# Moving the value projections of one half of a self attention from the end of an MLP to the head of the attention's lead-in, and loading its first stacks four heads at a time

### What is the reference?

```python
x = x + gelu(layernorm(x) @ W1 + b1) @ W2 + b2            # MLP of layer 0, on all 1,024 tokens
h = layernorm(x)
q, k, v = h @ wq.T + bq, h @ wk.T + bk, h @ wv.T + bv     # 16 heads of 16
scores = einsum('bhqd,bhkd->bhqk', q, k) * 16 ** -0.5
x = x + einsum('bhqk,bhkd->bhqd', softmax(scores), v) @ wo.T + bo
```

### What does the change do?

TensorE no longer makes the first half's values in turns 14 and 15. The first pair of tiles follows the second product of turn 14, in bank 2, just ahead of step -9; the second pair follows the second product of turn 15, in bank 3, ahead of step -8. ScalarE copies them after it has loaded the table for the exponent; GpSimd adds their bias at step -5 and no longer ahead of the lead-in. The first stacks (8 heads of keys, 8 of queries) are loaded in two times four heads, five issues each, the stores of items 6 and 7 behind both; unit 0 waits for the first four heads only, unit 1 for the others. The three warming matmuls after step -8 go.

```diff
+        second = stage(k_second=48, q_second=32)
...
+                if (c, q) == (0, 1):
+                    join(pe, second, "k_second q_second")
...
-            keys1(0, 4, 0)
-            queries1(0, 0)
+            sp_stored(sp, 4)
+            sp_load_k(sp, STK[:, 0], k1_parts[0], kst[0][0]["stk0_0"].sem, 0, QUAD)
+            sp_stored(sp, 5)
+            sp_load_q(sp, QS[:, 0], q1_parts, qst[0][0]["qstk0_0"].sem, 0)
+            sp_load_k(sp, STK[:, 0], k1_parts[0], second["k_second"].sem, QUAD, QUAD)
+            sp_load_q(sp, QS[:, 0], q1_parts, second["q_second"].sem, 1)
             sp_store(sp, (6, 7))
...
-                if i >= 14:
-
-                    pe.wait_ge(*it["res"].at(i - 7))
-                    pe_values(pe, 0, i - 14, i - 14)
             pe_m2(pe, F0, NC * HB - 2, TPC)
-
-            join(pe, vj[0], "vcopied")
+            pe.wait_ge(*F0["gelu"].at(NC * HB - 1))
+            pe_values(pe, 0, 0, 2)
+
+            pe.wait_ge(*it["res"].at(8))
             for s in EARLY1:
                 pe_self_step(pe, s)
             pe_m2(pe, F0, NC * HB - 1, TPC)
+            pe.wait_ge(*F0["gelu"].at(NC * HB))
+            pe_values(pe, 0, 1, 3)
...
-                if s < -1:
+                if -LEAD + 1 < s < -1:
                     pe_warm(3)
...
                 if s == A1_TR + 1:
-                    join(pe, F0, "gelu")
+                    join(pe, vj[0], "vcopied")
                     pe_norm_transposes(pe, A1[1])
...
-                    act.wait_ge(s_vw, 2)
-                if i >= 14:
-                    act_values(act, 0, i - 14, i - 14)
             nc.scalar.activation(table_load[:], half[:, 0:1], ACT.Exp)
+            act.wait_ge(s_vw, 2)
+            for i in range(2):
+                act_values(act, 0, i, 2 + i)
...
-            for i in range(2):
-                pool_values(pool, 0, i)
             pool_rstd(pool, A1[1])
             join(pool, A1[1], "xn")
             for s in STEPS1:
                 pool_self_step(pool, s)
+                if s == turn_rows(0):
+                    for i in range(2):
+                        pool_values(pool, 0, i)
```

### What did one profiled run look like?

One profiled execution on the slowest core, in us unless ns is written; L12 is line 12 of the kernel. 1 busy time (PEld: TensorE's weight loads), 2 busy tenths in 40 slices (PEclk: granted clock), 3 DMA queues, 4 the chain that ended last, 5 costly groups with the idle time before them and its releaser, 6 DMA issues.

```text
span 279.8 us, 4846 instructions; the slowest of 8 cores (272.5 to 279.8 us)
## 1 busy us (share of the span) xinstructions
PE 248.0 (89%) x1740; PEld 164.3 (59%) x1740; DVE 154.8 (55%) x307; ACT 138.0 (49%) x266; POOL 111.4 (40%) x181
## 2 busy tenths in 40 slices
PE   7699496999996999999996788999899888899895
PEld 5577362434454998978993335544344444766494
DVE  2286363344467648384518874667764455773532
ACT  1506304335866437447651333777778711353162
POOL 5137558343518079943022121431497843000300
PEclk9959965556999999999999997999999999999999
DMA  5984874623400000000394941455300000000001
GB/s 138 289 277 115 214 216 115 162 58 98 142 17 13 0 2 0 0 1 4 97 224 103 221 109 59 131 132 181 126 1 2 4 0 0 2 2 0 0 4 37
DMA packets 11059, 23.06 MB, mean 82 GB/s; under 512 B 2670, under 2 KB 7867, under 8 KB 10331
## 3 DMA queue, kind: packets, MB, share of 16 engines
q1 hardware_dynamic: 11035, 22.75, 29.7%
HBM read 18.58 MB, written 3.92 MB: 80 GB/s over the span
## 4 chain that ended last, share of the span: by engine, by line
PE 56%; DMA 14%; DVE 11%; ACT 6%; issue 5%; SPq 4%; POOL 3%; DVEq 0%; ACTq 0%; POOLq 0%
PE PS L357 6%; PE PS L358 5%; PE PS L359 5%; PE PS L565 5%; PE PS L539 4%; DMA STK<-q_parts 3%; DMA QS<-weights_ctx 3%; PE PS L481 3%; DMA PARTS<-weights_mlp 3%; PE PS L524 3%; PE PS L456 3%; DVE XTL L797 3%; PE PS L470 3%; DMA QS<-q_parts 2%; PE PS L409 2%
## 5 line engine op out<-in xcount | busy, mean ns | idle before, releaser
L737 ACT ACTIVATE PTG<-PS 128x512 f32<-128x512 f32 x64 | 34.8, 597 | 6.0 <-PE PS L539 5.7
L953 DVE TENSOR_REDUCE nmax<-PS 128x2 f32<-128x1024 f32 x25 | 30.4, 1222 | 11.6 <-PE PS L524 11.6
L839 DVE TENSOR_TENSOR GHL<-PTG,GHL 128x512 fp32r<-128x512 f32 (+1 forms) x24 | 17.3, 719 | 25.9 <-ACT GHL L687 25.9
L357 PE MATMUL PS<-XTH,WH 128*128 128x512 f32 (+1 forms) x72 | 27.0, 375 | 4.8 <-DVE XTL L797 4.8
L1005 POOL TENSOR_SCALAR var_eps<-mv 128x4 f32<-128x4 f32 (+1 forms) x8 | 2.1, 268 | 61.8 <-DVE mv L772 47.5
L358 PE MATMUL PS<-XTH,WL 128*128 128x512 f32 (+1 forms) x72 | 25.8, 358 | 0.0
L359 PE MATMUL PS<-XTL,WH 128*128 128x512 f32 (+1 forms) x72 | 25.6, 356 | 0.0
L539 PE MATMUL PS<-QS,STK 115*128 115x256 bf16 x128 | 23.5, 276 | 2.2 <-DVE nmax L953 2.1
L524 PE MATMUL PS<-STK,QS 112*128 112x512 bf16 x64 | 23.4, 388 | 2.3 <-DVE X L847 1.5
L704 ACT ACTIVATE PTG<-PS 77x512 f32<-77x512 f32 x32 | 17.3, 591 | 11.5 <-PE PS L456 11.4
L565 PE MATMUL PS<-PTG,VWT 128*32 128x256 f32 x256 | 20.9, 398 | 1.7 <-ACT OS L694 1.3
(11 more groups left out here) (149 smaller groups left out, 540.7 us busy)
## 6 DMA issues: line engine op xcount, KB each, us to landing
STK<-q_parts SPq DMA_DIRECT2D x8, 384.0 KB, 4.9
STK<-k_parts SPq DMA_DIRECT2D x8, 384.0 KB, 5.3
VWT<-weights SPq DMA_DIRECT2D x4, 512.0 KB, 3.6
PARTS<-weights_mlp SPq DMA_DIRECT2D x1, 2048.0 KB, 9.1
VWT<-weights SPq DMA_DIRECT2D x1, 1792.0 KB, 15.6
q_parts<-PARTS SPq DMA_DIRECT2D x12, 128.0 KB
k_parts<-PARTS SPq DMA_DIRECT2D x12, 128.0 KB
QS<-q_parts SPq DMA_DIRECT2D x4, 384.0 KB, 7.9
```

Of the source, the lines that this page charges most:

```text
L357: nc.tensor.matmul(out, lh, rh, start=(k == 0), stop=False)
L737: nc.scalar.activation(PT[:, k % EXPS, :], PS[:, st_bank(s, e), :], ACT.Exp, scale=SCALE).then_inc(C1["exped"].sem, 1)
L953: nc.vector.tensor_reduce(nmax1[:, c, q, j:j + 2], PS[:, smax_bank(m):smax_bank(m) + 2, :], AX.X, ALU.max, negate=True).then_inc(C1["maxed ...
```

### What were the times without the change?

| | |
|---|---|
| time, median of 3 runs | 282.4 us (281.4 to 283.55) |
| time of the profiled execution | 281.58 us |
| span of its slowest core (core 4) | 279.8 us |
| spans of the 8 cores | 272.5 to 279.8 us |
| PE, DVE, ACT, POOL busy in that span | 89%, 55%, 49%, 40% |
| granted TensorE clock of core 4 | 0.926 |

### What was expected?

The prediction took TensorE (turns 14 and 15), then VectorE in the lead-in, to bound the kernel. Moved values 1.4 us plus loads 0.5 us gave 282.4 - 1.9 = 280.5 us; likeliest 280.6 us, range 278.7 to 282.8.

### Did it help?

The edit cost 1.3% of the run time.

| | before | after |
|---|---|---|
| time, median | 282.1 us (281.4 to 283.55) | 285.06 us (283.93 to 286.93) |
| ratio, 95% interval | | 1.0129 (1.008 to 1.0178) |
| time of the profiled execution | 281.58 us | 286.93 us |
| span of its slowest core (core 4 in both) | 279.8 us | 285.1 us |
| PE, DVE, ACT, POOL busy | 89%, 55%, 49%, 40% | 87%, 55%, 48%, 39% |

The change made the kernel 1.3% slower. The forecast was 280.6 us. (Some executions, most of them on the chip of the last experiment, ran some per cent slower with the clock of several cores lower: the ratios and intervals in this document leave them out, while the times beside them are medians of all executions.)

The account below looks back on a forecast made before the run.

Parts of the forecast that it names:

- a saving of 1.9 us: At VectorE's wait for the MLP's last product: that product ends about 1.9 us sooner, and everything down to step 0 moves along.
- The step that failed: In the lead-in: mostly idle ScalarE and GpSimd take copies and bias; all maxima down to step 0 move about 1.9 us sooner.
- 1.4 us to the moved values: Ahead of the MLP's last product: the second pair of tiles goes behind it, into TensorE's 1.51 us wait; 1.4 us leave the path.
- 0.5 us to the loads by four heads: Before step -9: half as many bytes ahead let the stacks land before TensorE asks, near 145.3; 0.5 us more saved.
- hardly idle: VectorE, from the MLP's output at 149.29 to the last maxima before step 0, ending at 168.66, bounds the lead-in.
- The way to the other side: Second stacks late at step -1, or row loads late for step 0: TensorE idles, clock drops, 284 us; slower by over 1% 0.08.
- The margin of one to three us: Second stacks, issued up to 3 us later, needed at step -1 near 164: some 8 us to land leaves one to three.

Follow-up runs that it names:

- the last experiment: The changed kernel measured once more, nothing edited, against the kernel before on the same chip: 291.28 us against 291.17 us, ratio 1.0019 (0.991 to 1.0128).

### Why was the prediction wrong?

The prediction was 280.6 us, from a saving of 1.9 us; measured were 285.06 us against 282.1 us, 1.3% more than before (ratio 1.0129, 1.008 to 1.0178).

**The main cause.** GpSimd's two additions of the bias to the values used to run ahead of the lead-in (the steps in which only row maxima are made). The change moved them to step -5. There they ran at the very time at which VectorE subtracts `XTH` from `XF` to make `XTL`, the low parts of the normalized second half, for which TensorE waits before it can make keys. Both subtractions read two tensors in SBUF. They took 3.31 to 3.33 us in place of 1.29 us, on every one of the eight cores. TensorE waited 2.5 us for them (1.8 us on two cores) in place of 0.5 us, and then ran most of the first keys' product at the lower clock, 0.63 us a matmul in place of 0.40 us, on all eight cores. Two runs show it from both sides: with this one move made in the kernel before, and nothing else, the kernel took 284.44 us against 281.95 us (ratio 1.0103, 1.0063 to 1.0143); with the whole change but the additions held back until the subtractions were done it took 279.42 us against 281.95 us (ratio 0.9903, 0.9856 to 0.995).

**The step that failed.** The prediction said that ScalarE and GpSimd are mostly idle in the lead-in and take the copies and the bias there, and that all maxima, down to step 0 (the first step with the scores for the exponent), move with the MLP's output. It counted nothing for the overlap of the additions with VectorE's work. Measured, step 0 came 23.0 us after the output in place of 19.4 us, in the medians of the cores: 2.0 us more for the subtractions and 1.6 us more for the way from their end to step 0, at the lower clock. GpSimd was indeed idle at that place, but idle is not free: what counts is what VectorE does at the same time. The trace before would have shown that there is a price. In an earlier stage, on core 4, the same two subtractions ran beside GpSimd's splitting of weights (first GpSimd, then VectorE, the kernel before):

```profile
86.70 1.28 POOL L1034 TENSOR_TENSOR WL<-VWT,WH 128x512 fp32r<-128x512 f32 x1
87.95 1.05 POOL L1001 TENSOR_SCALAR WH<-VWT 128x512 fp32r<-128x512 f32 x1
89.09 1.60 POOL L1034 TENSOR_TENSOR WL<-VWT,WH 128x512 fp32r<-128x512 f32 x1
...
87.15 2.39 DVE L797 TENSOR_TENSOR XTL<-XF,XTH 128x512 fp32r<-128x512 f32 x2 [0.42 <-ACT XTH L652]
89.46 1.28 DVE L797 TENSOR_TENSOR XTL<-PS,XTH 128x512 fp32r<-128x512 f32 x2
```

With both inputs in SBUF the pair took 2.39 us; right behind it, with one input in PSUM and GpSimd still at work, 1.28 us. In the lead-in, with GpSimd idle, the first form took 1.29 us. The price in that earlier stage was thus 1.1 us, about half of the 2.0 us that it came to in the lead-in. The Trainium skill, SBUF — State Buffer, section Who interferes with whom, says that "a DVE instruction with two SBUF inputs contends with a GpSimd instruction that reads SBUF" and that an instruction with at most one SBUF input, outside the two-port modes, does not. With that rule the traces agree: 3.32 us beside the additions and 1.29 us without them, while a reduction from PSUM, with the held-back additions beside it, kept its 1.2 us.

**What was right: the gain ahead of it.** The MLP's output was forecast 1.9 us sooner; counted from the first load of the stacks it came after 9.6 us in place of 11.4 us, 1.75 us sooner in the medians of the cores. Where nothing took it back, a gain reached the end: the kernel with the additions held back, which is in effect what the prediction described, was 1% (2.5 us) faster than before. Its step 0 came 1.4 us sooner in the medians, with 29.4 us in place of 30.9 us, so 1.1 us of the 2.5 us has no place in the traces; the interval of the ratio alone runs from 1.4 to 4.1 us.

**What was wrong in its parts.** The sum gave 1.4 us to the moved values and 0.5 us to the loads by four heads. But step -9, the scores that stand ahead of the MLP's last product, needs both: once the values are out of its way, TensorE comes to these scores sooner and waits for the stacks instead. With the values moved, the additions held back and the stacks loaded whole, it waited 0.95 to 2.24 us for the queries' load there, the output came after 11.3 us and the kernel took 281.85 us against 281.95 us (ratio 0.9989, 0.9945 to 1.0032). So the 1.4 us needed the loads as well. The loads alone were not measured; the trace before bounds what they could give: TensorE waited for the stacks there on three cores only, 0.83, 0.29 and 0.32 us, where the prediction counted about 0.5 us (0.32 us is the entry of core 4, from which it was read). The two edits are not two terms of a sum. The prediction also called VectorE hardly idle from the MLP's output to the last maxima; on core 4 it was busy for 16.22 of those 19.37 us, and it waited for ScalarE or TensorE in most of the rest.

**The way to the other side.** The prediction named late second stacks and a clock that falls while TensorE waits for them, and gave 284 us for it. The 285.06 us measured are near that number by luck, as the loss came another way. The stacks didn't matter: after the change TensorE waited for no DMA between the MLP's output and step 0, on any core. The five more issues put the stores of items 6 and 7 later by 3.2 us, but the second stacks' loads by only 0.9 us in the median (13.2 us after the first load in place of 12.3 us). Before these loads the queue waits until the stores have landed, and that wait took up most of the delay: on core 4 it fell from 4.9 to 2.7 us. (The margin of one to three us that the prediction left for these loads was counted too high: its last issue, at 153.13 us, put off by 3 us and given 8 us to land, ends at 164.1 us, when step -1 was to need them near 164 us.) The clock did matter, but its fall had to do with VectorE and not with a load. With 12 warming matmuls in the wait for VectorE, and the subtractions still 3.33 us long, the clock stayed up on six cores and the keys' matmuls were back at 0.40 us; step 0 came 31.5 us after the first load in place of 32.6 us (29.4 us with no collision), and the kernel took 281.66 us against 281.95 us (ratio 0.9969, 0.9924 to 1.0014). Not every fall is the collision's: on two cores of the changed kernel (3 and 7) the clock fell just ahead of the subtractions, in or at the end of a wait of 1.15 us for GpSimd that the kernel before has as well.

**What stays open.** The medians of step 0 explain 1.8 us of the loss (32.6 against 30.9 us after the first load), the latest cores 3.0 us (35.0 against 32.0 us); measured were 3.0 us by the medians and 3.6 us by the ratio. In the trace after the change the stages ahead of it also ran later (first load at 137.1 us in the median, 134.4 us before). That isn't the program's: the kernels with the additions held back and with the warming matmuls, the same up to there, issued it at 134.6 and 133.6 us. Whether such an upstream delay is in the timed executions of the change too, so that its true ratio lies nearer to 1.01, the same kernel measured once more could not tell (1.0019, interval 0.991 to 1.0128). The times of the variants leave the same gap: against the changed kernel the one with the additions held back is better by 2.3% of the time before, some 6 us, and the one with warming matmuls by 1.6%, some 4.5 us, while their step 0 comes 3.2 and 1.2 us sooner. The kernel before was measured beside each, but the change on another occasion than the variants, so that there is a loss is shown, and its size beyond what the lead-in lost is not settled.

### What carries over to other kernels?

Before work is moved to an engine that is idle, look at what the neighbour does in that place: an instruction of GpSimd that reads SBUF beside a VectorE instruction with two SBUF inputs cost 2.0 us on the chain here, with 1.6 us more for the lower clock behind the wait, and holding it back by one semaphore wait turned a loss of 1.3% into a gain of 1%. Look in the same trace for the same instruction in a stage where both engines work: a longer duration there shows that there is a price (1.1 us there, 2.0 us in the new place). And where a step waits for two things that end close together, as for a block of matmuls and for a load, moving one of them can gain nothing until the other moves as well.

### What did the runs show of the hardware?

- The collision lengthens both sides, by very different amounts: VectorE's two subtractions from 1.29 to 3.32 us, GpSimd's two additions from 2.52 us (run beside a reduction from PSUM) to 2.95 us.
- One by one, on core 4 of the changed kernel, the instructions end as if they took turns. GpSimd's first addition, which starts first (159.26 us), keeps its 1.27 us. VectorE's first subtraction starts 0.17 us later and takes 1.65 us, in place of 0.69 us; GpSimd's second addition takes 1.72 us and VectorE's second subtraction 1.75 us. Each subtraction ends 0.55 us after the addition ahead of it. That one engine blocks the other in turn is a reading of these ends; no run tests it.
- Between the MLP's output and step 0, TensorE's granted clock fell to 0.50 on all eight cores of the changed kernel, for 3 to 7 us. On core 4 TensorE had been busy for 9.06 of the 12.00 us from 147 to 159 us and then waited 2.5 us for VectorE; the clock fell near 162 us, within that wait, and was back near 168.5 us. On three more cores it fell in the last microsecond of the wait, on two 0.2 to 0.5 us after it, and on cores 3 and 7 just ahead of the subtractions.
- With the wait filled by matmuls whose result nobody reads, the clock stayed at 1.00 on six of eight cores. A fall is not tied to the collision alone: on core 6 of the kernel with the additions held back, and on core 5 of the kernel before, where TensorE waited only 0.5 us for the subtractions, the first keys' product had matmuls of 0.63 us too, and the way from the subtractions to step 0 took 10.6 us there in place of 9.0 us.
